# The loop over pairs of images written out as a straight program, in a GroupNorm and linear-attention kernel

**Trace summary.** How to read it: one execution, slowest core, us unless ns; L and a number is a source line. 1 busy time by engine, 2 the same in 40 slices (tenths; PEclk the granted TensorE clock), 3 DMA queues, 4 the chain that set the end, 5 groups by cost and what they waited for, 6 DMA issues and landing times.

```text
span 1364.4 us, 23192 instructions
## 1 busy us (share of the span) xinstructions
PE 1288.6 (94%) x5892; PEld 870.5 (64%) x5892; DVE 1032.8 (76%) x1831; ACT 687.5 (50%) x1345; POOL 770.0 (56%) x979
## 2 busy tenths in 40 slices
PE   0999999899999999989999899999999899999996
PEld 0666767566675666657666576666667566676663
DVE  6486969679596795958779597895968769596656
ACT  0664545545455464545545455454555545455450
POOL 1574656646565565656656466564656646566570
PEclk9999999999999999999999999999999999999998
DMA  7413909358192663908558092662909449192426
GB/s 292 178 70 133 361 19 345 133 174 320 56 365 76 237 257 108 373 16 314 180 174 319 33 358 106 246 249 96 367 33 323 173 158 336 41 357 97 160 88 247
DMA packets 140543, 271.76 MB, mean 199 GB/s; under 512 B 8560, under 2 KB 8560, under 8 KB 140400
## 3 DMA queue, kind: packets, MB, share of 16 engines
q1 hardware_dynamic: 140400, 270.04, 54.8%
HBM read 135.79 MB, written 134.22 MB: 198 GB/s over the span
## 4 chain that ended last, share of the span: by engine, by line
PE 80%; DVE 10%; issue 4%; ACT 2%; SPq 1%; DMA 1%; POOL 1%; DVEq 0%; ACTq 0%; POOLq 0%
PE ps_qk L582 27%; PE ps_xT L594 13%; PE ps_ring L682 8%; PE ps_ring L678 8%; PE ps_S L624 7%; PE ps_S L625 7%; DVE bn L782 4%; PE ps_ring L651 4%; DVE xT_lo L841 2%; PE ps_kT L610 2%; ACT xT_hi L499 1%; PE ps_ring L636 1%; DVE mv L795 1%; PE ps_ring L707 1%; SPq L300 1%
## 5 line engine op out<-in xcount | busy, mean ns | idle before, releaser
L405 POOL TENSOR_TENSOR xT_lo<-xT_whole,xT_hi 128x512 fp32r<-128x512 f32 x240 | 308.2, 1284 | 465.3 <-ACT xT_whole L506 463.2
L499 ACT ACTIVATE xT_hi<-ps_xT 128x512 fp32r<-128x512 f32 x512 | 305.5, 597 | 467.2 <-PE ps_S L625 420.7
L582 PE MATMUL ps_qk<-X,W_fold 128*128 128x512 f32 x1024 | 522.7, 597 | 1.2 <-POOL W_fold L369 1.2
L594 PEld LDWEIGHTS ps_xT<-identity,X 128*128 128x128 f32 x2048 | 254.5, 141 | 252.4 <-issue 227.2
L387 POOL TENSOR_SCALAR X<-X,scale_a,beta 128x512 f32<-128x512 f32 x512 | 388.3, 768 | 9.4 <-POOL scale_a L374 9.1
L884 DVE TENSOR_TENSOR X<-ps_ring,X 128x512 f32<-128x512 f32 x496 | 324.9, 683 | 52.1 <-PE ps_ring L682 50.0
L782 DVE BATCH_NORM_STATS2 bn<-X 128x6 f32<-128x512 f32 x512 | 323.7, 680 | 4.2 <-DMA X<-in_x_dram 3.2
L594 PE MATMUL ps_xT<-identity,X 128*128 128x128 f32 x2048 | 309.6, 274 | 3.2 <-DVE xT_lo L841 3.0
L841 DVE TENSOR_TENSOR xT_lo<-ps_xT,xT_hi 128x512 fp32r<-128x512 f32 x272 | 185.4, 682 | 145.3 <-ACT xT_hi L499 144.9
L624 PE MATMUL ps_S<-xT_hi,kT_hl 128*128 128x512 f32 x512 | 231.8, 453 | 18.9 <-issue 17.1
L582 PEld LDWEIGHTS ps_qk<-X,W_fold 128*128 128x128 f32 x1024 | 187.8, 190 | 51.3 <-issue 16.1
(11 more groups left out here) (82 smaller groups left out, 877.5 us busy)
## 6 DMA issues: line engine op xcount, KB each, us to landing
X<-in_x_dram SPq DMA_DIRECT2D x256, 512.0 KB, 5.9
out_dram<-X SPq DMA_DIRECT2D x256, 512.0 KB, 4.8
X<-in_L_conv_Wv_dram SPq DMA_DIRECT2D x1, 1024.0 KB, 12.8
xT_whole<-in_L_conv_bv_dram SPq DMA_DIRECT2D x1, 256.0 KB, 7.0
X<-in_L_conv_Wq_dram SPq DMA_DIRECT2D x1, 128.0 KB, 2.5
X<-in_L_conv_Wk_dram SPq DMA_DIRECT2D x1, 128.0 KB, 2.5
b_raw<-in_L_conv_bq_dram SPq DMA_DIRECT2D x1, 0.2 KB, 6.1
b_raw<-in_L_conv_bk_dram SPq DMA_DIRECT2D x1, 0.2 KB, 6.5
```

Source lines behind the costliest of these rows:

```text
L405: nc.gpsimd.tensor_tensor(xT_lo[:, j, :], xT_whole[:, :], xT_hi[:, j, :].bitcast(f32), ALU.subtract).then_inc(s_xTlo[BY_POOL], 1)
L499: nc.scalar.activation(xT_hi[:, s % CHUNKS, :], ps_xT[s % 2][:, :], ACT.Copy).then_inc(s_xThi, 1)
L582: mm = nc.tensor.matmul(ps_qk[t % 2][:, :], W_fold[parity][:, c, :], X[parity][:, c, t * TN:(t + 1) * TN], start=(c == 0), stop=(c == CC - 1))
L594: last = nc.tensor.transpose(ps_xT[s % 2][:, c * P:(c + 1) * P], X[parity][:, c, s * P:(s + 1) * P], identity[:, :])
```

**Old kernel.**

| | before |
|---|---|
| time, median of 3 runs | 1367.03 us (1365.66 to 1370.26) |
| profiled execution: its own time | 1366.09 us |
| profiled execution: span | 1364.4 us |
| mean granted clock of TensorE | 0.995 |
| TensorE matmuls busy | 1288.6 us (94%) |
| VectorE busy | 1032.8 us (76%) |
| GpSimd busy | 770.0 us (56%) |
| ScalarE busy | 687.5 us (50%) |
| instruction queues | 1.72 MB in 143 packets |

**Task.**

```python
def _gn(v, G=32, eps=1e-5):
    B_, C_, H_, W_ = v.shape
    g = v.reshape(B_, G, C_ // G, H_, W_)
    m = jnp.mean(g, axis=(2, 3, 4), keepdims=True)
    s = jnp.var(g, axis=(2, 3, 4), keepdims=True)
    return ((g - m) / jnp.sqrt(s + eps)).reshape(v.shape)

def _L0_conv_ref(x, Wq, bq, Wk, bk, Wv, bv, gamma):
    xf = x.reshape(b, c, n)
    q = jnp.einsum('bcn,dc->bdn', xf, Wq) + bq[None, :, None]
    k = jnp.einsum('bcn,dc->bdn', xf, Wk) + bk[None, :, None]
    v = jnp.einsum('bcn,oc->bon', xf, Wv) + bv[None, :, None]
    vk = jnp.einsum('bcn,bdn->bcd', v, k)
    out = jnp.einsum('bcd,bdn->bcn', vk, q)
    return gamma * out.reshape(b, c, h, w) + x

x = x + _L0_conv_ref(_gn(x), Wq, bq, Wk, bk, Wv, bv, gamma)
```

**Modification.** The helper that lays out the periods no longer makes a loop. Each engine's program holds all 17 periods one after the other, with the period number a constant; the parity of a period is p % 2, as it was. The functions that make a period are not touched.

```diff
         def periods(eng, period):
 
-            period(0, 0)
-            with eng.Fori(0, IMAGES // 2 - 1) as it:
-                period(it * 2 + 1, 1)
-                period(it * 2 + 2, 0)
-            period(IMAGES - 1, 1)
-            period(IMAGES, 0)
+            for p in range(IMAGES + 1):
+                period(p, p % 2)
```

**Estimate beforehand.** TensorE was taken to bound the kernel around the loop, with six jumps back costing 19.5 us (3.25 us each). 1367.0 - 19.5 = 1347.5 us; predicted 1348 us, range 1343 to 1358 us.

**After the run.** New time over old: 0.9856, so faster.

The straight program takes 1347.95 us (1347.54 to 1348.55, 4 runs), where the kernel before takes 1367.36 us (1365.66 to 1370.26, 4 runs): a ratio of 0.9856, 95% interval 0.9839 to 0.9874, or 19.4 us less. The forecast was 1348 us.

What follows compares the result with a forecast made beforehand.

Steps and rivals of the forecast that it cites:

- What bounds the kernel: Around the loop: TensorE bounds the kernel; its idle time inside is nearly all six "issue" waits before x·k, 17.1 us.
- The size: Between variance products: 13 periods and six jumps take 1066.9 us against 1047.4 us undisturbed; 19.5 us gained, 3.25 a jump.
- what follows the stall: After each jump back: counted together with the stall in the 3.25 us a jump, with no size of its own.
- Waits on registers: In the periods' waits: wait values become constants, off the path since TensorE is full; no gain counted.
- The text: Instruction queues: the loop already streams its text (1.10 + 0.62 MB); straight text should stream too, at 0.4% of DMA engines.
- The rival that was named: Straight text late at each of 16 boundaries, 1.5 us each: 24 us less 19.5 gives 1372 us; slower 0.03.

**Why the prediction was right.**

**The main cause.** The six jumps back of TensorE's loop left it without instructions for 2.6 to 3.2 us each, 17.1 us in the profiled execution, because the text behind the jump was fetched only once the jump was taken: in each of the six waits one packet of 16 KB was under way in the queue that carries TensorE's text. That packet took 0.9 to 1.3 us; the wait lasted another 1.6 to 1.8 us after it, and what fills these is open. The straight program has no jump: those waits are gone, and the time went from 1367.36 to 1347.95 us. With the loop put back on TensorE alone the kernel took 1369.95 us and had the same six waits (17.0 us); with the loop kept on every engine and only hint_back_edge set, it took 1349.12 us, the wait at the first jump was 0.25 us, and no packet of text is listed from 240 to 1225 us.

**What bounds the kernel.** The prediction said that TensorE is full around the loop, so that each us it stands idle there is a us of the whole. Right: TensorE is busy 94% of the span, and where only the other engines kept their jumps, the kernel took 1349.91 us, although ScalarE ran dry for up to 2.3 us at a jump.

**The size.** The prediction did not take the 17.1 us of the waits as the gain, but the distance between like points of the periods: 13 periods took 1066.9 us, 19.5 us more than 13 undisturbed ones of 80.57 us. That step made the number right: the medians moved by 19.4 us and those 13 periods by 20.0 us. That 19.5 us came within 0.1 us of the medians is luck in part: in 13 further executions the kernel before took from 1361.98 us, at a mean granted clock of 0.997, to 1374.87 us, at 0.991. That is 14 to 27 us more than the straight program. The excess over the stalls is TensorE's clock. After the first two of the six jumps the periods were 4.8 and 4.0 us over the undisturbed ones, after the other four only 2.5 to 2.8 us; the stretch around the second stall, from 426 to 435 us, has a granted clock of 0.81. In the kernel before, the 3.9 us behind the first stall and the 11 us around the third read:

```profile
263.60:267.50 3.90, 3.83 (x11) 2.20 (x12) 0.69 (x1) 0.60 (x1) 3.90 (x6) 0.70 0.03 8
...
591.00:602.00 11.00, 8.11 (x37) 5.08 (x36) 2.59 (x5) 3.62 (x9) 8.55 (x17) 1.00 0.02 6
...
265.13 3.57 PE L582 MATMUL ps_qk<-X,W_fold 128*128 128x512 f32 x4
...
1003.98 1.88 PE L582 MATMUL ps_qk<-X,W_fold 128*128 128x512 f32 x4
```

The last three numbers of the first two lines are granted clock, share of DMA and GB/s: 0.70 of full speed behind the first stall, 1.00 around the third. The last two lines are four projections behind the first stall, where the granted clock is 0.51 from 265.13 to 268.20 us, and the same four at a later boundary where it is 1.00: 3.57 against 1.88 us, nearly twice the time. The prediction had put these extra us down to "what follows the stall" without naming the clock.

**Waits on registers.** The prediction took the change from computed counts to constants as free of gain. Right: straight text with all of the loop's register arithmetic, 23122 instructions, took 1347.9 us, and the straight program with 18535 took 1347.95 us.

**The text.** The prediction argued that 1.72 MB in the instruction queues shows a loop that streams its text in each turn as a straight program would, so that the straight text is no more expensive. Right: the first x·k product of a period waits at most 0.2 us at every boundary of the straight program. And the loop did stream. From 240 to 1225 us the queue with TensorE's text moved 54 packets in the kernel before, and 40 in straight text with the same register instructions; the other 14, some two a jump, go with the jumps. The loop with the hint, for which no packet is listed in that stretch, moved 0.33 MB in all; the kernel before moved 1.72 MB and the straight program 1.19 MB. What a body held on chip would need was the author's estimate: no run shows a body that is held there. The text took 0.3% of the DMA engines, where 0.4% was forecast.

**The rival that was named.** Stalls of late text at each of 16 boundaries would have given 1372 us. The 1.5 us for each was the author's assumption. None came: the periods are 80.50 to 80.57 us long after, all of them.

**What to carry to other kernels.**

Where the bounding engine runs a loop with a large body, look at its first instruction after each jump back. Here a wait of "issue" stood there as often as the loop turned less one (six times, 17.1 us), with a packet of text under way in each, and without the jumps the time fell by 19.4 us. Measure such a wait as the distance between like points of two turns against two undisturbed ones: where the granted clock fell to 0.83 behind a stall of 2.8 us, the jump cost 4.3 us. Writing the loop out removed the waits here, and setting hint_back_edge did the same to within 1.2 us with the loop kept; leaving the loops of the engines with slack cost some 2 us (1349.91 against 1347.95 us).

**What the runs showed of the hardware that was not expected.**

- The loop with the hint moved 0.33 MB in the two instruction queues, the loop without it 1.72 MB, and the straight program 1.19 MB. With the hint no packet is listed from 240 to 1225 us. Why was not tested, and no run shows where the text came from.
- A stall was followed by a lower clock at both jumps of the kernel whose loop turned three times over four periods (0.83 from 425 to 435 us, 0.72 from 754 to 760 us), and at two of the six jumps of the kernel before (0.70 from 263.6 to 267.5 us, 0.81 from 426 to 435 us). The stalls of the two kinds do not differ in length (2.6 us with the lower clock at the second jump, 2.9 us without it at the third), so the price of a jump is either about 2.7 us or 4 to 5 us; with the loop on TensorE alone, the last two of six cost 5.1 and 5.6 us, with a granted clock of 0.79 from 919 to 927 us and 0.77 from 1082 to 1097 us. This fits the spread of the looped kernel (1362 to 1375 us over 13 runs, against 1347.5 to 1348.6 us over 4 of the straight one): in those 13, the mean granted clock is 0.997 in the two shortest runs and 0.990 to 0.991 in the three longest. Which of their jumps had the lower clock is not on record.
